# Attention on transposed scores: row maxima from one set of scores, exp on a second, transposed set

### What is the reference?

```python
xn = layernorm(x)                                  # x: (8, 512, 512)
q, k, v = split(xn @ Wqkv.T)                       # 16 heads of 32
q = q * cos + rotate_half(q) * sin                 # the same for k
scores = q @ k.T / sqrt(32) + causal_mask          # 512 x 512 per head
attn = softmax(scores) @ v
y = x + attn @ WO.T
y += (silu(xn @ gate_w.T * gate_s) * (xn @ up_w.T * up_s)) @ down_w.T * down_s   # 1408 inner
```

### Which lines change?

The core of attention is written anew, and the order of steps with it; the gate, up, down and out products stay in kind. The queries and keys are projected directly in transposed form (weights stationary, 512 tokens moving), so `turn_qk` is gone, and VectorE's stream shuffle and GpSimd do the rotation. A group of four heads is now one step. Its scores are made once in query strips for the maxima alone, in three rounds that share one set of four PSUM banks. The maxima are turned, and the scores are made a second time with keys on the partitions, with the maximum subtracted by a further matmul, in three more rounds; ScalarE takes exp of each round, GpSimd zeroes the part of the diagonal blocks that the mask forbids, and the result goes against the values without a transpose. The row sums are made by TensorE with a `pick` matrix. A score product has 32 contracted rows, so it takes three terms, and each head lies in its own 32 rows of the array. The batches are no longer a loop but unrolled. PSUM's banks: four for scores, two `ps_a` for projections and for the values with the row sums, two `ps_f` for gate, up, down and out.

```diff
+S_ROUNDS = (((3, 0),), ((2, 0), (0, 3 * P)), ((1, 0),))
+T_ROUNDS = (((0, 0),), ((1, 0), (3, 3 * P)), ((2, 0),))
+T_WIDTH = (4 * P, 4 * P, 2 * P)
+def group(a, fill, late=()):
+    f = dict(enumerate(fill))
+    return [
+        ("scores", a, 0), ("max", a, 0), *f[0],
+        ("scores", a, 1), ("max", a, 1), *f[1],
+        ("scores", a, 2), ("max", a, 2), ("shift", a), *f[2],
+        ("turn_m", a), *f[3],
+        ("scores_t", a, 0), ("exp", a, 0), *f[4],
+        ("scores_t", a, 1), ("exp", a, 1), ("split_p", a, 0), *f[5],
+        ("scores_t", a, 2), ("exp", a, 2), ("lo_p", a, 0), ("split_p", a, 1), *f[6],
+        ("lo_p", a, 1), ("split_p", a, 2), ("values", a, 0), *f[7],
+        ("lo_p", a, 2), ("values", a, 1), *f[8],
+        ("values", a, 2), ("norm", a), *f[9],
+    ]
...
+        if g == 0:      # fillers: values' projection, next q and k, the last batch's out
+            fill = [v[0] + weights(4), v[1] + weights(5), v[2] + weights(6), v[3] + weights(7), q + o[0] + weights(8),
+                    k + hq + weights(9), o[1] + o[2] + hk + weights(10, 11), o[3], weights(12), weights(13)]
+        elif g in (1, 2):      # c[n]: gate and up of a chunk; six chunks, or five
+            fill = [c[0][0] + c[0][1], c[1][0] + c[1][1], c[2][0] + c[2][1], q, k, hq + c[3][0] + c[3][1], hk + c[4][0] + c[4][1],
+                    c[5][0], c[5][1], []]
...
+            elif not last:      # g == 3; tx, ln: the next batch's x; d: down
+                fill = [tx[0] + tx[1] + ln[2] + d[0][:1], d[0][1:] + ln[3], tx[2] + d[1][:1] + tx[3], d[1][1:], q, k + hq,
+                        hk + d[2] + d[3][:1], d[3][1:], [], []]
...
         @block.tensor
+            def scores(a, r):
+                par = a % 2
+                if r == 0:
+                    pe.wait_ge(qk_lo, 2 * a + 2)
+                    pe.wait_ge(exp_done, 3 * a)
+                else:
+                    pe.wait_ge(max_done, 3 * a + r)
+                for n, (i, at) in enumerate(S_ROUNDS[r]):
+                    width = (i + 1) * P
+                    for qp, kp in TERMS:
+                        for h in range(GH):
+                            rows = slice(h * HD, (h + 1) * HD)
+                            nc.tensor.matmul(ps_s[:, h, at:at + width], qkT[rows, par, 0, qp, i * P:(i + 1) * P],
+                                             qkT[rows, par, 1, kp, 0:width], ...)
+                for n, (i, at) in enumerate(S_ROUNDS[r]):
+                    for h in range(GH):
+                        last = nc.tensor.matmul(ps_s[:, h, at + i * P:at + (i + 1) * P], ident_b[:, :], mask[:, :], ...)
+                last.then_inc(scored, 1)
+            def scores_t(a, r):
+                par = a % 2
+                if r == 0:
+                    pe.wait_ge(mT_done, a + 1)
+                else:
+                    pe.wait_ge(exp_done, 3 * a + r)
+                for n, (j, at) in enumerate(T_ROUNDS[r]):
+                    width = (TILES - j) * P
+                    for qp, kp in TERMS:
+                        for h in range(GH):
+                            rows = slice(h * HD, (h + 1) * HD)
+                            nc.tensor.matmul(ps_s[:, h, at:at + width], qkT[rows, par, 1, kp, j * P:(j + 1) * P],
+                                             qkT[rows, par, 0, qp, j * P:SEQ], ...)
+                    for h in range(GH):
+                        rows = slice(h * HD, (h + 1) * HD)
+                        last = nc.tensor.matmul(ps_s[:, h, at:at + width], minus[rows, :],
+                                                mT[rows, j:TILES, :].rearrange("p i q -> p (i q)"), ...)
+                last.then_inc(t_scored, 1)
+            def values(a, r):      # waits for p_lo of the round; three terms of 4 heads, then the row sums
...
+                for j, at in T_ROUNDS[r]:
+                    for pp, vp in TERMS:
+                        for h in range(GH):
+                            nc.tensor.matmul(ps_a[0][h * HD:(h + 1) * HD, j * P:SEQ],
+                                             v[:, vp, j, g * P + h * HD:g * P + (h + 1) * HD],
+                                             p_s[pp][:, h, at:at + width], ...)
+                    for i in range(j, TILES):
+                        for pp in (HI, LO):
+                            for h in range(GH):
+                                last = nc.tensor.matmul(ps_a[1][h * HD:(h + 1) * HD, 0:P], pick[:, TILES - 1 - i:TILES - 1 - i + HD],
+                                                        p_s[pp][:, h, at + (i - j) * P:at + (i - j + 1) * P], ...)
-            def turn_qk, score, turn_p, turn_inv, values(b, row)
         @block.vector
-            def take_qk, score, take_p, row_sums
+            def maxima(a, r):
+                dve.wait_ge(scored, 3 * a + r + 1)
+                for i, at in S_ROUNDS[r]:
+                    last = nc.vector.tensor_reduce(top[:, i, :], ps_s[:, :, at:at + (i + 1) * P], AX.X, ALU.max)
+                last.then_inc(max_done, 1)
+            def shift(a):       # the maxima less a constant, as two bfloat16 parts, into m
+            def lo_p(a, r):
+                dve.wait_ge(p_hi, 3 * a + r + 1)
+                nc.vector.tensor_tensor(p_lo_s[r], probs[r][:, :, :], p_hi_s[r][:, :, :], ALU.subtract).then_inc(p_lo, 1)
+            def norm(a):        # reciprocal, four stream shuffles that spread it, one product
         @block.scalar
-            def exp(b, n), take_p
+            def exp(a, r):
+                act.wait_ge(t_scored, 3 * a + r + 1)
+                act.wait_ge(valued, a)
+                nc.scalar.activation(probs[r][:, :, :], ps_s[:, :, 0:T_WIDTH[r]], ACT.Exp, scale=SCORE).then_inc(exp_done, 1)
+            def split_p(a, r):
+                act.wait_ge(p_masked, 3 * a + r + 1)
+                nc.scalar.activation(p_hi_s[r][:, :, :], probs[r][:, :, :], ACT.Copy).then_inc(p_hi, 1)
         @block.gpsimd
+            def project_qk(a, which):       # x_sin *= sin, then x_cos += x_sin, 128x512 each
+            def exp(a, r):
+                pool.wait_ge(exp_done, 3 * a + r + 1)
+                diagonals = [probs[r][:, :, at:at + P] for _, at in T_ROUNDS[r]]
+                for n, d in enumerate(diagonals):
+                    last = nc.gpsimd.affine_select(out=d, in_=d, compare_op=ALU.is_ge, fill=0.0, base=0,
+                                                   pattern=[[0, GH], [1, P]], channel_multiplier=-1)
+                last.then_inc(p_masked, 1)
```

### What does the profiler show before the change?

The page is one execution under the profiler, slowest core; times in us unless marked ns, Lnnn a source line. Parts: engine busy times, 40 slices in busy tenths (PEclk is TensorE's granted clock), DMA queues, the critical chain, the costliest instruction groups (busy, mean ns, idle before and its releaser), DMA issues.

```text
span 1379.4 us, 34061 instructions
## 1 busy us (share of the span) xinstructions
PE 1237.9 (90%) x10944; PEld 723.0 (52%) x10944; DVE 938.7 (68%) x2518; ACT 773.1 (56%) x2249; POOL 521.1 (38%) x667
## 2 busy tenths in 40 slices
PE   2665999999898998999999999999989899999999
PEld 1333555556545665456554655456555565556554
DVE  4475785588836887378854888458873788648872
ACT  2694664377715775167742777247761677427770
POOL 2673433344332443334332443423434243334422
PEclk9776999999999999999999999999999999999999
DMA  5341001100001000110011000110001100010001
GB/s 185 93 127 43 2 2 32 62 2 2 9 31 56 2 2 17 49 32 2 2 32 63 2 2 2 32 64 2 2 17 40 40 2 2 24 54 2 2 2 46
DMA packets 19201, 40.83 MB, mean 30 GB/s; under 512 B 2368, under 2 KB 2496, under 8 KB 19008
## 3 DMA queue, kind: packets, MB, share of 16 engines
q1 hardware_dynamic: 19008, 38.42, 9.0%
HBM read 30.03 MB, written 8.39 MB: 28 GB/s over the span
## 4 chain that ended last, share of the span: by engine, by line
PE 58%; DVE 14%; issue 12%; ACT 11%; DMA 2%; POOL 2%; DVEq 1%; ACTq 0%; SPq 0%; POOLq 0%
PE ps_f L510 13%; PE ps_a L429 13%; PE ps_f L527 9%; PE ps_t L473 7%; DVE ps_s L683 3%; PE ps_o L487 3%; PE ps_s L457 3%; PE ps_o L406 3%; PE ps_t L406 3%; ACT probs L842 3%; PE ps_a L445 2%; ACT pT L854 2%; DMA x_in<-x_dram 2%; ACT tanh L870 2%; DVE inner L709 1%
## 5 line engine op out<-in xcount | busy, mean ns | idle before, releaser
L842 ACT ACTIVATE probs<-ps_s,neg_max 128x384 f32<-128x384 f32 (+3 forms) x512 | 270.0, 527 | 230.0 <-DVE neg_max L683 228.7
L429 PE MATMUL ps_a<-wqkv_s,xT 128*128 128x384 f16 x1536 | 303.7, 340 | 26.8 <-DVE qkT L673 19.3
L692 DVE SCALAR_TENSOR_TENSOR pT<-ps_t,pT 128x384 f16<-128x384 f32 (+3 forms) x512 | 249.8, 488 | 78.2 <-ACT pT L854 74.4
L683 DVE CUSTOM_DVE_ANT_0 ps_s<-ps_s,mask 128x384 f32<-128x384 f32 (+3 forms) x512 | 252.2, 493 | 59.2 <-PE ps_s L457 53.7
L473 PE MATMUL ps_t<-ident,probs 128*128 128x128 f32 x1280 | 233.9, 281 | 39.5 <-ACT probs L842 21.5
L473 PEld LDWEIGHTS ps_t<-ident,probs 128*128 128x128 f32 x1280 | 161.1, 142 | 149.8 <-ACT probs L842 84.7
L429 PEld LDWEIGHTS ps_a<-wqkv_s,xT 128*128 128x128 f16 x1536 | 149.6, 101 | 146.9 <-issue 50.8
L854 ACT ACTIVATE pT<-ps_t 128x384 f16<-128x384 f32 (+3 forms) x512 | 221.3, 432 | 8.0 <-PE ps_t L473 7.2
L954 POOL TENSOR_TENSOR qk_parts<-qk,qk_parts 128x256 f16<-128x256 f32 x256 | 166.2, 670 | 134.6 <-ACT qk_parts L831 127.6
L944 POOL TENSOR_TENSOR qk<-x_cos,x_sin 128x256 f32<-128x256 f32 x128 | 92.9, 725 | 295.8 <-DVE x_sin L659 295.1
L510 PE MATMUL ps_f<-xT,wg_s 128*128 128x512 f16 x704 | 190.0, 384 | 7.7 <-DVE inner L709 7.5
(11 more groups left out here) (70 smaller groups left out, 1421.7 us busy)
## 6 DMA issues: line engine op xcount, KB each, us to landing
x_in<-x_dram SPq DMA_DIRECT2D x32, 256.0 KB, 3.6
x_res<-x_dram SPq DMA_DIRECT2D x32, 256.0 KB, 2.7
y_dram<-pT SPq DMA_DIRECT2D x32, 256.0 KB, 2.0
hT<-wqkv_dram SPq DMA_DIRECT2D x6, 512.0 KB, 6.0
hT<-wg_dram SPq DMA_DIRECT2D x8, 352.0 KB, 3.6
hT<-wu_dram SPq DMA_DIRECT2D x8, 352.0 KB, 3.1
hT<-wd_dram SPq DMA_DIRECT2D x8, 352.0 KB, 3.0
hT<-wo_dram SPq DMA_DIRECT2D x2, 512.0 KB, 3.9
```

Of the source, the lines that this page charges most:

```text
L429: last = nc.tensor.matmul(ps_a[:, 0:3 * P], xT[:, xp, k, t * P:(t + 1) * P], wqkv_s[:, wp, k, g * 3 * P:(g + 1) * 3 * P], start=(k == 0 an ...
L683: nc.vector.tensor_tensor_reduce(out=ps_s[n % 2][:, 0:width], in0=ps_s[n % 2][:, 0:width], in1=mask[:, SEQ - width:SEQ], scale=-SCORE, sca ...
L692: nc.vector.scalar_tensor_tensor(pT[:, row % 2, h, LO, 0:width], ps_t[n % 2][:, 0:width], P_SCALE, pT[:, row % 2, h, HI, 0:width], ALU.mul ...
L842: nc.scalar.activation(probs[:, n % 2, 0:width], ps_s[n % 2][:, 0:width], ACT.Exp, bias=neg_max[:, n % 4:n % 4 + 1], scale=-1.0, accum_out ...
```

### How long did it take before?

| what | value |
|---|---|
| median of 3 runs | 1379.45 us (1379.29 to 1382.84) |
| span of the profiled execution | 1379.4 us |
| TensorE matmuls, busy | 1237.9 us (90%), x10944 |
| VectorE, busy | 938.7 us (68%) |
| ScalarE, busy | 773.1 us (56%) |
| GpSimd, busy | 521.1 us (38%) |
| TensorE busy from 0 to 100 us, and from 100 to 235 us | 48.45 us, 113.56 us |
| TensorE busy from 1195 us to the end | 173.89 us of 184.40 us |
| the chain that ended last, by engine | PE 58%, DVE 14%, issue 12%, ACT 11% |

### What was predicted before the run?

TensorE was taken to bound the kernel: 57 us removed less 41 added is 16 less a batch; with 10 to 14 idle, 148 a batch, seven batches 1036 us plus some 245 gives 1280 us, range 1195 to 1375 us.

### Did it help?

The edit cost 3.0% of the run time.

The changed kernel took 1424.34 us, median of four runs (1422.49 to 1424.73), against 1379.89 us for the kernel before in runs beside them: a ratio of 1.0305, interval 1.0285 to 1.0325. It is slower by 3%. The profiled execution spans 1422.9 us.

The account below looks back on a forecast made before the run.

Parts of the forecast that it names:

- a batch of 148 us: Whole kernel: the batch period falls from 160 us to 144 to 152 us, likeliest 148; seven batches take 1036 us.
- TensorE's added work would be 41 us a batch: New attention on TensorE: scores, maximum's matmul, mask and small transposes, values and row sums take 10.2 us a group, 41 a batch.
- The two sets of scores: New score matmuls on TensorE, three terms each: both sets take about 4.2 us a group if heads in separate rows overlap.
- an overlap of 2.7 for heads side by side: Value matmuls, four heads in 32 columns each: 0.020 us each, overlapping by 2.7; heads in separate rows were assumed to overlap likewise.
- The risk named beside it: Score matmuls of 32 rows don't overlap: 40 us a batch more, near 1500 us; slower by any way had chance 0.16.
- the removed work was 57 us a batch: TensorE's old attention: transposes of probabilities, queries and keys, old scores and values, and the turned inverse go, some 57 us.
- the net 16 us: TensorE's work per batch: removed work less added work leaves 16 us less a batch.
- The float32 transposes of the probabilities: Old attention on TensorE: removing them saves 31.2 us in 172 us, so 29 us a batch.
- idle time would stay at 10 to 14 us: TensorE's idle time per batch: 10 to 14 us as before, fillers covering most of a group's chain; one set of score banks.
- The chain of a group: Attention group: three maxima, turn and three exps of 2 us, near 19 us against 36 us of TensorE's group.
- VectorE would be near 94 us a batch: VectorE's load: 5.5 us of maxima and 5.5 us of low parts a group, ending near 94 us a batch, below TensorE.
- the first batch, head and tail take 245 us: Outside the seven repeated batches: the first batch, head and tail take some 245 us, against 260 before.

### Why was the prediction wrong?

The forecast was 1280 us, from a batch of 148 us, of which TensorE was to be busy for 134 us and idle for 14 us. A batch is 163.3 us, busy 142.2 and idle 21.1, and the kernel takes 1424.34 us where the kernel before takes 1379.89 us. Of the 144 us by which the forecast missed, seven batches give 107 us, 57 us by busy and 50 us by idle time, and the first batch with head and tail the other 36 us.

**Main cause.** The change took little work from TensorE and doubled TensorE's idle time. In a batch its busy time fell from 149.8 to 142.2 us and its idle time rose from 10.2 to 21.1 us. The largest of TensorE's waits, 9.1 us a batch, is for the low parts of the probabilities, which come out of a chain of exp on ScalarE, mask on GpSimd, high part on ScalarE and low part on VectorE, for rounds of up to 2048 columns at some 2 us a pass. With VectorE's low parts left out, and all the matmuls kept, the kernel took 1364.04 us, 60 us less than the change and below the kernel before; a batch was 156.9 us and TensorE's idle time 15.0 us of it. That one pass accounts for more than the whole 44 us of loss, though not for the distance to the forecast: 1364.04 us is still 84 us above it. TensorE's wait in front of the value products fell from 9.1 to 3.2 us a batch by it, and its waits for VectorE's other passes did not fall. With a reduction of the same length in the place of the subtraction the kernel took 1413.01 us, so 49 of the 60 us come with any pass of that length in that place, and 11 us with what the subtraction reads beside GpSimd. How much of the 60 us is the pass's own 2.3 us a round and how much its queueing behind other passes wasn't tried by itself.

**That TensorE's added work would be 41 us a batch: right as a sum, less so in its terms.** The 456 matmuls of 512 columns of projections, gate, up, down and out take 98.5 us at 0.216 us each, and the turned x about 2.5 us; of the 142.2 us busy some 41 us are left for attention. That remainder holds time lost to a lower clock too: added up piece by piece from 885.6 us on, each matmul group from its start to the next start less the waits, attention took 37.6 us of the batch. The two sets of scores took 3.7 us a group, where 4.2 us were forecast. The forecast named an overlap of 2.7 for heads side by side but priced the scores at 3.05; at 2.7 they are 4.7 us a group and the maximum's matmul 0.8, some 2.5 us a batch more, so part of the agreement is luck. The risk named beside it, heads in separate rows that don't overlap, did not come (the time of near 1500 us given for it was itself too low, as 40 us more in each of seven batches make 1560): twelve score matmuls of 512 columns, four heads by three terms, began at 941.24 us and the next group at 941.90 us, 0.055 us each against 0.216 us alone, an overlap of 3.9. The Trainium skill, TensorE: Matmul & The Clock Gate, in "Measured speedup vs the span model", has 3.07 for four tiles of 32 rows; measured here it is better.

**That the removed work was 57 us a batch, and the net 16 us: the first step that failed.** The float32 transposes of the probabilities were priced by their busy time, 29 us a batch. A matmul's busy time has a tail under which the next one already runs. In the chain of the kernel before, four of these transposes move TensorE on by 0.44 us, where their busy time is 0.60 us, so 160 of them take 17.6 us (19.9 us piece by piece, with the slower ones behind a wait). These are two pieces of the kernel before, in order of time:

```profile
640.68 0.44 PE ps_t L473 x4
...
641.17 0.45 PE ps_a L445 x8
```

The whole old attention, by the same account as above (149.8 less 67.4 us for 312 matmuls of 512 columns, 31.2 us for 192 of 384 at 0.1625 us, and 2.5 us), was 48.7 us, so the net was 7.6 us and not 16. Piece by piece, as for the new attention, the old took 48.3 us from 555 to 715 us, 10.7 us more than the new: some 5 us of the 8 us that are lacking are prices, and the rest is time at a lower clock, as said below. The price of the added work was taken by what each matmul moves TensorE on, that of the removed work by union of busy time: two measures in one difference.

**That idle time would stay at 10 to 14 us: the second step that failed.** The chain of a group was counted up to the last exp, 19 us, and held against 36 us of TensorE's group. The mask, the high and the low part come after it, each queued in a fixed order among the fillers' own passes: from the end of an exp to the products that used it 14.5 us passed (1028.0 to 1042.5 us). It is also uneven: the third group of a batch has one chunk less of gate and up work, and TensorE stood for 6.0 us there. The chain is on several engines at once, which the small repairs show: the mask moved to TensorE took 3.2 us of idle time a batch away and cost 5.0 us of matmuls (1437.9 us); layernorm moved behind the masks left 4.9 us of a 6 us wait and delayed the next batch (1433.5 us); one chunk of gate and up moved into the empty slots gave 1.9 us a batch (1413.58 us). That VectorE would be near 94 us a batch was low by 7 (403.64 us over four): the maxima and the low parts were put at 5.5 us a group each, where the rate of 0.69 us for 512 columns gives 6.9 us for their 5120 columns, and they took 5.9 and 6.4 us. GpSimd, which wasn't priced at all, went from 59 to 85 us.

**The clock.** Within the 6.0 us wait, from 1036.5 to 1042.5 us, while TensorE stood idle, the granted clock fell, and the value products behind the wait began at the lower clock:

```profile
1036.50:1039.50 3.00, 0.00 (x0) 0.00 (x0) 0.72 (x2) 2.21 (x3) 3.00 (x4) 1.00 0.01 3
1039.70:1042.40 2.70, 0.00 (x0) 0.00 (x0) 2.70 (x3) 1.58 (x2) 1.44 (x1) 0.50 0.00 0
1042.50:1046.30 3.80, 3.80 (x92) 2.65 (x96) 2.40 (x2) 0.00 (x0) 0.94 (x1) 0.50 0.02 4
...
1042.50:1048.60 6.10, 4.73 (x100) 2.94 (x100) 4.62 (x12) 0.01 (x1) 0.94 (x1) 0.68 0.01 3
1048.60:1056.00 7.40, 7.13 (x62) 3.83 (x62) 6.50 (x8) 1.71 (x3) 3.99 (x4) 1.00 0.22 71
```

The levels are 1.2 GHz (0.50) and 2.4 GHz (1.00); the mean of 0.68 means that about two thirds of those 6.1 us were at 1.2 GHz. Eight matmuls of 512 columns took 3.41 us at the lower level and 1.73 us at the higher, so a wait costs more than its own length. Added up over the stretches at 0.50 within four batches, TensorE was busy at 1.2 GHz for 6.7 us a batch, and for 1.6 us in the kernel before. Half of that is lost, 3.3 us a batch against 0.8: about 2.5 us a batch more, which stand in the busy time.

**That the first batch, head and tail take 245 us: wrong by 36 us.** They take 281 us, against 260 before. In the first 280 us TensorE is idle for 114 us; in the first 260 us of before, for 73 us. The largest of its waits in the first 260 us is again that for the low parts of the probabilities, 39.5 us, and 24.4 us are for the normalized x. The gate and up products of the first batch also come later: in the new order they stand in the third group, behind the flag of the inner weights. The first gate product starts at 171.5 us, where it started at 130.6 us, and the chain before it holds a run of GpSimd's low parts of the down weights. The chain of the kernel after, and TensorE's waits in that stretch:

```profile
137.15 13.97 POOL wd_s L824 x6
...
171.50 3.41 PE ps_f L493 x8
```

```profile
139.35 0.62 PE L471 MATMUL ps_a<-p_hi,v 128*32 128x512 f16 x4 [15.66 <-DVE probs L642]
...
167.00 1.15 PE L420 MATMUL ps_s<-qkT 32*128 32x384 f16 x12 [14.01 <-issue]
```

Leaving out the low parts shortened this part by some 15 us. The place of the gate products and the loading of the weights are read from the traces alone; no run changed them.

### What carries over to other kernels?

Price removed and added work of TensorE by the same measure, the time by which a run of matmuls moves the chain on, and check it against the sum of a whole batch. Count a chain to the instruction that TensorE waits for, through every engine and with what stands ahead of each pass in that engine's fixed order, and hold it against the fillers that are left at that point, group by group and not on average. Rounds of 2048 columns make each link of the chain 2 us long; the kernel before, with 64 small units a batch, had 10 us of idle time. That smaller rounds would help here is a guess, which no run tried.

### What did the runs show of the hardware?

A VectorE pass over two operands in SBUF holds off a GpSimd operation that begins beside it. In the kernel after, a rotation product that takes 1.27 us took 3.22 us when the low-part pass had begun just ahead of it:

```profile
953.04 2.28 DVE L642 TENSOR_TENSOR probs<-probs,p_hi 128x2048 f16<-128x2048 f32 x1
...
953.23 3.22 POOL L842 TENSOR_TENSOR x_sin<-x_sin,rope_s 128x512 f32<-128x512 f32 x1 [0.94 <-DVE x_sin L619]
```

Over four kinds of GpSimd operation the means stand above the medians by 94 us in all (for this product 1736 against 1272 ns, 64 times: 30 us). With a reduction over one SBUF operand in the place of the low-part pass, 2.28 us as well, the mean of this product was 1269 ns. In the third group's chain the two masks from 1033.58 us took 2.09 us with the low-part pass beside them, and 1.21 us where the layernorms had been moved and no such pass lay beside them. With the reduction the whole kernel took 1413.01 us, 11 us less. A batch was no shorter: TensorE's idle time fell by 1.3 us, and its matmuls took 1.4 us longer, as more of them ran at 1.2 GHz. The Trainium skill, SBUF — State Buffer, in "SBUF: two separate sides", tells of an exclusive lock between GpSimd and a VectorE operation with two SBUF inputs; the traces agree with it.

Four heads in separate rows of 32 overlapped by 3.9, and the 512-column case cost 0.055 us a matmul.
